# Causal attention in a fused transformer program: scores in four row tiles, and a key tile of a quarter of the size

## The chip, the cores and the metric

The program runs on one core of a Trainium2 chip, as one launch. The metric is device time in microseconds (us), the median of several runs. The engines are TensorE (PE, with its weight loads as PEld), VectorE (DVE), ScalarE (ACT), GpSimd (POOL) and the DMA queues of SyncE (SP).

## The reference

The reference is a chain of six blocks on x, shaped (32, 64, 128), with a context of (32, 1601, 128): cross attention, linear attention, a dense and a sparse feed-forward block, cross attention, linear attention, and a mixture of experts. What is changed lies in the third block, `_L0_ffn_ref`, and there in the causal attention of its dense path:

```python
q = (x @ wq).reshape(b, s, H, hd)        # H = 16 heads of hd = 8; s = 64 tokens, b = 32
k = (x @ wk).reshape(b, s, H, hd)
v = (x @ wv).reshape(b, s, H, hd)
scores = jnp.einsum('bqhd,bkhd->bhqk', q, k) / np.sqrt(hd).astype(np.float32)
scores = jnp.where(causal, scores, jnp.finfo(scores.dtype).min)
attn = jax.nn.softmax(scores, axis=-1)
o = jnp.einsum('bhqk,bkhd->bqhd', attn, v).reshape(b, s, d)
h = x + rmsnorm(o @ wo, attn_norm_w)
```

## The kernel before

The 2048 tokens are 16 tiles of 128 tokens, each tile two sequences of 64. `causal_attention` is one stage of the program, with a block for each engine; the stages `route` and `experts` stand before it and `feed_forward` behind it. It works in four groups of four token tiles (`GT = 4`), numbered 0 to 3; groups 0 to 2 are one loop body (`groups`), and group 3 stands behind the loop, without the steps that prepare a next group.

TensorE hands its results to the two reading engines through lanes: a `Lane` is a ring of PSUM banks of 512 columns with a count of full and a count of free banks. VectorE's lane has four banks, ScalarE's two. `Fill` waits for a free bank and writes it, `Take` waits for a full one and reads it. The order of the banks of a group is written out by hand in `V_ORDER` and `S_ORDER`, and every engine follows it.

All 16 heads of a token share the 128 partitions of qT and kT, 8 partitions for each head. For the scores of one head the other heads' partitions must not count, so `write_keys` (L1538) writes, for each sequence, a copy of its keys for every head, multiplied by a mask of that head's partitions: `keys` holds for each of 8 sequences 16 heads of 64 keys. A matmul of K=128 then gives 8 heads x 64 keys = 512 columns for 64 queries. Two matmuls, one for each sequence of the token tile, fill the two halves of the partitions of one bank; two banks hold the 16 heads of a tile. VectorE writes the keys of token tiles 0 to 2, GpSimd those of tile 3.

In a group the steps are:

- TensorE: scores of four tiles (L1583), k and q of the next group (L1561, L1562), then for each tile the transposes of the exponents (`turn_exps`, L1594) and the product with the values (`attend`, L1605), the transposes of one tile running ahead of the attend of the tile before; then the values of the next group (L1570), the transposes of o (L1629) and the output projection (L1636).
- VectorE: for each tile two takes of scores with the causal mask added (L1704) and a maximum (L1708); then k (L1719), and in turn the keys of a tile and `take_o` (L1713, L1714) of a tile, then the values (L1724) and the projection (L1743).
- GpSimd: for each tile the maximum is subtracted (L1545, a "shift"); then its keys.
- ScalarE: exponents (L1659), the copy of q (L1671), the copies of the transposed exponents (L1667, `take_exps`), the copy of the transposed o (L1686), squares for the norm.

Before the loop stands a prologue for group 0: k, q and values, with the keys.

Of the kernel before, what the change touches and what calls it, by code (L numbers as in the profile page):

```python
# [13 lines left out]
ALU = mybir.AluOpType  # L14
ACT = mybir.ActivationFunctionType
X = mybir.AxisListType.X

P = 128
B, S, D = 32, 64, 128
# [5 lines left out]
H, HD = 16, 8  # L25
# [61 lines left out]
def under(ap, n):  # L87

    return ap.unsqueeze(1).broadcast_to([ap.shape[0], n, ap.shape[1]])
# [404 lines left out]
def flat(ap):  # L494
    return ap.rearrange("p a b -> p (a b)")
# [14 lines left out]
class Fill:  # L510
# [5 lines left out]
    def __call__(self, matmuls):  # L516
        self.pe.wait_ge(self.lane.free, self.t.next())
        matmuls(self.lane.ps[:, self.k % self.lane.banks, :]).then_inc(self.lane.full, 1)
        self.k += 1

    def wait_emptied(self):

# [968 lines left out]
def causal_attention(nc, ident, t):  # L1491
# [4 lines left out]


    HV = HD + 1
    with ExitStack() as stack:
        m = Memory(nc, stack, "attn0")  # L1500
        xnT = m.sb("xnT", [P, GC])
        qT = m.sb("qT", [P, GC])
        kT = m.sb("kT", [P, GC])
        keys = m.sb("keys", [P, 2 * GT, H, S])
        vals = m.sb("vals", [P, 2 * GT, H, HV])
        sc = m.sb("scores", [P, GT, H, S])
        mx = m.sb("max", [P, GT, H])
# [7 lines left out]
        chain = m.sem("vector_chain")  # L1515
        xnT_ready = m.sem("xnT_ready")
        vals_preset = m.sem("vals_preset")
        keys_vector = m.sem("keys_vector")
        keys_pool = m.sem("keys_pool")
        scores_ready = m.sem("scores_ready")  # L1520
# [1 line left out]
        exps_ready = m.sem("exps_ready")  # L1522
        block = stack.enter_context(nc.Block())

        V_ORDER = ["s0", "s0", "s1", "s1", "s2", "s2", "s3", "s3", "k", "o0", "o1", "o2", "o3", "v", "v", "wo"]
        S_ORDER = ["q", "e0", "e0", "e1", "e1", "e2", "e2", "e3", "e3", "o"]
        VT, ST = len(V_ORDER), len(S_ORDER)
        PRE_V = 3
# [4 lines left out]

        def write_keys(eng, c):

            src = kT[:, c * P:(c + 1) * P].rearrange("p (b k) -> p b k", b=2).unsqueeze(2).broadcast_to([P, 2, H, S])
            of_head = t.own[:, :].rearrange("p (h d) -> p h d", d=HD)[:, :, 0].unsqueeze(1).unsqueeze(3)
            return eng.tensor_tensor(keys[:, 2 * c:2 * c + 2, :, :], src, of_head.broadcast_to([P, 2, H, S]), ALU.mult)  # L1538

        @block.gpsimd  # L1540
        def _(pool):
            def group_steps(it, is_last):
                for c in range(GT):
                    pool.wait_ge(scores_ready, it * GT + (c + 1))
                    pool.tensor_tensor(sc[:, c, :, :], sc[:, c, :, :], over(mx[:, c, :], S),  # L1545
                                       ALU.subtract).then_inc(shifted, 1)
                if not is_last:
                    pool.wait_ge(vl.free, it * VT + (v_at("k") + vl.banks))
                    write_keys(pool, 3).then_inc(keys_pool, 1)

            pool.wait_ge(vl.free, 1 + vl.banks)
            write_keys(pool, 3).then_inc(keys_pool, 1)
            groups(pool, lambda it: None, group_steps, lambda n: None)

        @block.tensor
        def _(pe):
            v, s = Fill(pe, vl), Fill(pe, sl)

            def queries_and_keys(g):
                pe.wait_ge(xnT_ready, g + 1)  # L1560
                v(lambda bank: pe.matmul(bank, t.wk[:, :], xnT[:, :], start=True, stop=True))  # L1561
                s(lambda bank: pe.matmul(bank, t.wq[:, :], xnT[:, :], start=True, stop=True))  # L1562

            def values():
                for i in range(2):
                    def fill(bank):
                        for j in range(4):
                            b = 4 * i + j
                            for half in range(2):
                                last = pe.matmul(bank[64 * half:64 * half + 64, j * D:(j + 1) * D],  # L1570
                                                 xnT[:, b * S:(b + 1) * S], t.wv[:, :], start=True, stop=True)
                        return last
                    v(fill)

            def scores(it, c):
                if c < GT - 1:
                    pe.wait_ge(keys_vector, it * (GT - 1) + (c + 1))
                else:
                    pe.wait_ge(keys_pool, it + 1)
                for half in range(2):  # L1580
                    def fill(bank):
                        for u in range(2):
                            last = pe.matmul(bank[64 * u:64 * u + 64, :], qT[:, c * P + 64 * u:c * P + 64 * u + 64],  # L1583
                                             flat(keys[:, 2 * c + u, half * 8:half * 8 + 8, :]), start=True, stop=True)
                        return last
                    v(fill)

            def turn_exps(it, c):
                pe.wait_ge(exps_ready, it * GT + (c + 1))
                pairs = ex[:, c, :, :].rearrange("p (j t) k -> p j (t k)", t=2)  # L1590
                for half in range(2):
                    def fill(bank):
                        for i in range(4):
                            last = pe.transpose(bank[:, i * P:(i + 1) * P], pairs[:, half * 4 + i, :], ident[:, :])  # L1594
                        return last
                    s(fill)
                return s.t.value() + sl.banks

            def attend(c, exT_ready):
                pe.wait_ge(sl.free, exT_ready)  # L1600

                def fill(bank):
                    for j in range(H // 2):
                        for u in range(2):
                            last = pe.matmul(bank[64 * u:64 * u + 64, j * 2 * HV:(j + 1) * 2 * HV],  # L1605
                                             exT[:, c % 2, j, 64 * u:64 * u + 64],
                                             flat(vals[:, 2 * c + u, 2 * j:2 * j + 2, :]), start=True, stop=True)
                    return last
                v(fill)

            def group_products(it, is_last):
                s.wait_emptied()
                for c in range(GT):
                    scores(it, c)
                if not is_last:
                    queries_and_keys(it + 1)
                ready = turn_exps(it, 0)
                for c in range(GT):
                    next_ready = turn_exps(it, c + 1) if c + 1 < GT else None
                    attend(c, ready)  # L1620
                    ready = next_ready
                o_ready = v.t.value() + vl.banks
                if not is_last:
                    values()
                pe.wait_ge(vl.free, o_ready)

                def fill(bank):
                    for c in range(GT):
                        last = pe.transpose(bank[:, c * P:(c + 1) * P], o[:, c, :], ident[:, :])  # L1629
                    return last  # L1630
                s(fill)
                s.wait_emptied()

                def fill(bank):
                    for c in range(GT):
                        last = pe.matmul(bank[:, c * D:(c + 1) * D], oT[:, c * P:(c + 1) * P], t.wo[:, :], start=True, stop=True)  # L1636
                    return last
                v(fill)

            def enter(it):  # L1640
                v.enter(it, VT)
                s.enter(it, ST)

            def leave(n):
                v.leave(n)
                s.leave(n)

            pe.wait_ge(t.attention_loaded, t.ATTENTION)
            queries_and_keys(0)
            values()  # L1650
            groups(pe, enter, group_products, leave)
# [47 lines left out]
        def _(dve):  # L1699
            take, step = Take(dve, vl), Chain(dve, chain)  # L1700

            def take_scores(it, c):
                for half in range(2):
                    take(lambda bank: dve.tensor_tensor(sc[:, c, half * 8:half * 8 + 8, :],  # L1704
                                                        bank.rearrange("p (h k) -> p h k", h=8),
                                                        under(t.causal[:, :], 8), ALU.add))
                take.wait_taken()
                dve.tensor_reduce(mx[:, c, :], sc[:, c, :, :], X, ALU.max).then_inc(scores_ready, 1)  # L1708

            def take_o(c):  # L1710
                def out_of(bank):
# [17 lines left out]
                write_keys(dve, c).then_inc(keys_vector, 1)  # L1729

            def group_steps(it, is_last):
                for c in range(GT):
                    take_scores(it, c)
                if not is_last:
                    take_k()
                for c in range(GT):
# [8 lines left out]
            prime(dve, vl, lambda: dve.memset(scratch[:, 1:2], 0.0))  # L1745
            dve.wait_ge(t.attention_loaded, t.ATTENTION)
            dve.tensor_copy(vals[:, :, :, HD], under(t.parity[:, :], 2 * GT)).then_inc(vals_preset, 1)
            take_k()
            for c in range(GT - 1):
                keys_of(c)  # L1750
# [825 lines left out]
```

## Time and profile before

| | us |
|---|---|
| median of 3 runs | 1790.73 |
| lowest and highest | 1782.14 and 1792.51 |
| profiled execution, its own time | 1789.68 |
| its span, first to last instruction | 1787.9 |

The mean granted clock of TensorE over the profiled execution is 0.922 of full speed. The stage of the change lies from about 386 to 519 us of the span. The views name times from the span's start; a line such as L1583 is a line of the kernel before, and a matmul in float32 stands in the trace as two records.

### The profile page before, as it was taken

The numbers are of one execution on the slowest core, as the hardware profiler recorded it, in microseconds if no ns is written. First come the engines' busy times: TensorE is split into PE (matmuls) and PEld (weight loads), VectorE is DVE, ScalarE is ACT, GpSimd is POOL, SyncE is SP. The second block draws the span as 40 slices with busy tenths as digits, with TensorE's granted clock in tenths as the row PEclk, the third lists the DMA queues.
The fourth block names the chain that finished last, engine by engine and source line by source line (L and its number), as shares of the span: only waits on it lengthen the run. The fifth ranks groups of instructions, "written<-read, shape, count | busy, mean of one in ns | idle before, by whom it ended". The sixth has DMA issues, their size and how long they took to land. (4 is left out here: it accounts for less than half of the span.)

```text
span 1787.9 us, 55555 instructions
## 1 busy us (share of the span) xinstructions
PE 1522.7 (85%) x23067; PEld 1052.7 (59%) x23067; DVE 1217.7 (68%) x3859; ACT 780.1 (44%) x1079; POOL 537.3 (30%) x344
## 2 busy tenths in 40 slices
PE   5887786978779569999999999999999999968537
PEld 3555454645445236767676666767676767744427
DVE  4555555678753658888787888788887878556513
ACT  2333212234333225656565656556565656510214
POOL 0001100015312235445353535444453535110044
PEclk9999886998769779999999999999999999989669
DMA  7797002000000512122221312122222212000275
GB/s 289 292 361 267 14 1 66 0 1 1 0 1 0 197 54 98 62 94 77 80 95 63 104 56 102 63 95 64 93 83 74 97 60 81 4 10 1 74 264 181
DMA packets 62821, 161.66 MB, mean 90 GB/s; under 512 B 12914, under 2 KB 33045, under 8 KB 62240
## 3 DMA queue, kind: packets, MB, share of 16 engines
q1 hardware_dynamic: 61088, 155.23, 24.7%
q8 instruction: 170, 2.79, 0.7%
q0 software_dynamic: 1504, 3.17, 0.5%
q14 instruction: 59, 0.48, 0.1%
HBM read 112.80 MB, written 6.66 MB: 67 GB/s over the span
## 5 line engine op out<-in xcount | busy, mean ns | idle before, releaser
L2342 ACT ACTIVATE xa_prob<-xa_ps_e,xa_key_fill 128x1024 f32<-128x1024 f32 (+1 forms) x416 | 458.5, 1113 | 366.3 <-PE xa_ps_e L2219 364.4
L2379 DVE CUSTOM_DVE_ANT_0 xa_junk<-xa_ps_s,xa_fill_row 128x512 f32<-128x512 f32 x768 | 490.4, 687 | 73.3 <-PE xa_ps_s L2181 35.0
L2219 PEld LDWEIGHTS xa_ps_e<-xa_qb,xa_keys 64*128 64x128 bf16 x9984 | 289.5, 95 | 115.5 <-issue 51.8
L2219 PE MATMUL xa_ps_e<-xa_qb,xa_keys 64*128 64x128 bf16 x9984 | 349.3, 217 | 9.3 <-DVE xa_qb L2403 8.6
L2232 PE MATMUL xa_ps_o<-xa_prob,xa_vals 128*32 128x192 f32 (+1 forms) x3328 | 203.9, 333 | 0.5 <-ACT xa_prob L2342 0.4
L2181 PE MATMUL xa_ps_s<-xa_keys,xa_qb_top 64*128 64x512 bf16 x768 | 148.2, 383 | 22.5 <-DVE xa_tops L2379 11.6
L2096 POOL TENSOR_TENSOR xa_k_rest<-xa_kf,xa_k_part 128x1601 f32<-128x1601 f32 x32 | 103.6, 3237 | 181.0 <-ACT xa_k_part L2318 181.0
L2126 POOL TENSOR_SCALAR xa_fill_row<-xa_mask_row 128x1601 f32<-128x1601 uint8 x32 | 48.9, 1529 | 309.3 <-DVE xa_top_parts L2396 298.0
L2160 PE MATMUL xa_ps_s<-xa_ctxT,xa_wkT 128*128 128x512 f32 (+1 forms) x256 | 123.8, 573 | 21.0 <-DMA xa_ctxT<-in_ctxT 21.0
L2365 DVE SCALAR_TENSOR_TENSOR xa_kf<-xa_ps_s,xa_bk,xa_mask_row 128x512 f32<-128x512 f32 (+1 forms) x128 | 80.6, 632 | 69.2 <-PE xa_ps_s L2160 69.0
L2166 PE MATMUL xa_ps_s<-xa_wvT,xa_ctxT 128*128 128x128 f32 (+1 forms) x832 | 124.6, 289 | 0.0
L2235 PEld LDWEIGHTS xa_ps_o<-xa_prob,xa_vals 128*32 128x32 f32 (+1 forms) x3328 | 108.3, 110 | 27.0
L2235 PE MATMUL xa_ps_o<-xa_prob,xa_vals 128*32 128x64 f32 (+1 forms) x3328 | 122.6, 219 | 0.0
L2166 PEld LDWEIGHTS xa_ps_s<-xa_wvT,xa_ctxT 128*128 128x128 f32 (+1 forms) x832 | 99.0, 187 | 22.3 <-DVE xa_vals L2414 8.4
L2101 POOL TENSOR_TENSOR xa_k_part<-xa_k_rest,xa_k_part 128x1601 bf16<-128x1601 f32 x32 | 104.0, 3251 | 24.1 <-issue 15.8
L2232 PEld LDWEIGHTS xa_ps_o<-xa_prob,xa_vals 128*32 128x32 f32 (+1 forms) x3328 | 70.8, 109 | 47.5 <-issue 31.7
L443 ACT ACTIVATE xa_prob<-xa_ps_s,xa_shift 128x512 f32<-128x512 f32 x64 | 37.2, 594 | 99.0 <-DVE xa_shift L474 99.0
L2413 DVE COPY xa_vals<-xa_ps_s 128x384 f32<-128x384 f32 (+1 forms) x128 | 61.3, 479 | 23.6 <-PE xa_ps_s L2166 21.6
L1538 POOL TENSOR_TENSOR attn_keys<-attn_kT,ffn_own 128x2048 f32<-128x2048 f32 x4 | 23.0, 5745 | 168.0 <-DVE attn_kT L1719 168.0
L325 PE MATMUL xa_ps_s<-xa_ctxT,xa_fold 128*64 128x512 f32 (+1 forms) x256 | 55.1, 578 | 17.4 <-DMA xa_ctxT<-in_ctxT_by_chunk 12.8
L2181 PEld LDWEIGHTS xa_ps_s<-xa_keys,xa_qb_top 64*128 64x128 bf16 x768 | 37.3, 94 | 50.1 <-DVE xa_tops L2379 43.5
L2160 PEld LDWEIGHTS xa_ps_s<-xa_ctxT,xa_wkT 128*128 128x128 f32 x256 | 40.5, 195 | 44.4 <-issue 19.9
(354 smaller groups left out, 2387.5 us busy)
## 6 DMA issues: line engine op xcount, KB each, us to landing
xa_keys<-xa_k_part SPq DMA_DIRECT2D x384, 100.1 KB, 2.5
xa_ctxT<-in_ctxT_by_chunk SPq DMA_DIRECT2D x16, 1601.0 KB, 9.5
xa_ctxT<-in_ctxT SPq DMA_DIRECT2D x32, 800.5 KB, 4.8
xa_ctx<-in_ctx SPq DMA_DIRECT2D x32, 768.0 KB
moe_weights<-in_L_ffn_w SPq DMA_DIRECT2D x23, 578.0 KB, 5.7
xa_mask_row<-in_mask_row SPq DMA_DIRECT2D x32, 200.1 KB, 5.1
xa_vals<-in_vals_row SPq DMA_DIRECT2D x2, 1664.0 KB, 11.5
moe_sorted_x<-moe_empty_row SPq DMA_DIRECT2D x1, 2967.0 KB
```

Source lines behind the costliest of these rows:

```text
L2096: pool.tensor_tensor(k_rest[:, :], kf[:, :], k_part[0][:, :], ALU.subtract).then_inc(rest_ready, 1)
L2101: pool.tensor_tensor(k_part[2][:, :], k_rest[:, :], k_part[1][:, :], ALU.subtract).then_inc(part_ready[2], 1)
L2160: pe.matmul(out[:, 0:w], wk[:, :], ctxT[x % 2][:, c:c + w], start=True, stop=True).then_inc(s_full, 1)
L2166: last = pe.matmul(out[0:r, (j % 4) * D:(j % 4 + 1) * D], ctxT[x % 2][:, j * P:j * P + r], wv[:, :], start=True, stop=True)
L2181: pe.matmul(ps_s[:, (k + t) % BANKS, 0:w], flat(qb_top[x % 2][rows, a, :, :]), keys[x % 3][rows, a, c:c + w], start=True, stop=True).then_ ...
L2219: last = pe.matmul(ps_e[0:r, k % 2, t, a * P:(a + 1) * P], keys[b % 3][rows, a, j * P:j * P + r], flat(qb[b % 2][i][rows, a, :, :]), start ...
L2232: pe.matmul(ps_o[32 * k:32 * k + 32, 0:3 * S], vals[b % 2][0:r, j, k, :], p[0:r, 3 * S * k:3 * S * (k + 1)], start=(j == 0), stop=(j == NC ...
L2235: last = pe.matmul(ps_o[32 * k:32 * k + 32, 3 * S:4 * S], vals[b % 2][0:r, j, 4 + k, :], p[0:r, (A_HEADS + k) * S:(A_HEADS + k + 1) * S], ...
L2342: act.activation(prob[u % 3][0:r, :], flat(ps_e[0:r, k % 2, :, :]), ACT.Exp, bias=key_fill[0:r, b, j:j + 1], scale=SCALE).then_inc(e_free, 1)
L2365: dve.scalar_tensor_tensor(out=kf[:, c:c + w], in0=src[:, 0:w], scalar=bk[:, 0:1], in1=mask_row[x % 2][:, c:c + w], op0=ALU.add, op1=ALU.m ...
L2379: dve.tensor_tensor_reduce(spare[:, 0:w], src[:, 0:w], fill_row[:, c:c + w], 1.0, -3.0e38, ALU.add, ALU.max, tops[:, PAIRS * t + a, piece: ...
L2413: dve.tensor_copy(dst[:, :, 0:4, 0:3 * HD], src[:, :, 0:cut].rearrange("p j (k d) -> p j k d", k=4))
```

## The change

- The partitions are taken as four row tiles of 32 (`ROW_TILES = 4`), each with four heads (`HP = 4`). `keys` holds for each sequence 4 copies in place of 16: copy h serves head h of every row tile. The mask `own4`, 128 x 4, is reduced once from `own` on VectorE; GpSimd waits for it with `own_ready`.
- A score matmul has K=32, M=64 and 256 columns (4 heads x 64 keys). A row tile writes a bank of its own; the first 256 columns of the bank belong to one token tile, the next 256 to the second. So two token tiles share four banks, and these are asked for together (`Fill.banks`).
- VectorE takes the four banks, each with four heads of two token tiles, and then forms the two maxima. The number of banks, takes and maxima in a group is as before.

```diff
+    def banks(self, n):
+        out = []
+        for _ in range(n):
+            self.pe.wait_ge(self.lane.free, self.t.next())
+            out.append(self.lane.ps[:, self.k % self.lane.banks, :])
+            self.k += 1
+        return out
...
-        keys = m.sb("keys", [P, 2 * GT, H, S])
+        own4 = m.sb("own4", [P, HP])
+        keys = m.sb("keys", [P, 2 * GT, HP, S])
...
-        V_ORDER = ["s0", "s0", "s1", "s1", "s2", "s2", "s3", "s3", "k", "o0", "o1", "o2", "o3", "v", "v", "wo"]
+        V_ORDER = [*["s0"] * ROW_TILES, *["s1"] * ROW_TILES, "k", "o0", "o1", "o2", "o3", "v", "v", "wo"]
...
-            src = kT[:, c * P:(c + 1) * P].rearrange("p (b k) -> p b k", b=2).unsqueeze(2).broadcast_to([P, 2, H, S])
-            of_head = t.own[:, :].rearrange("p (h d) -> p h d", d=HD)[:, :, 0].unsqueeze(1).unsqueeze(3)
-            return eng.tensor_tensor(keys[:, 2 * c:2 * c + 2, :, :], src, of_head.broadcast_to([P, 2, H, S]), ALU.mult)
+            src = kT[:, c * P:(c + 1) * P].rearrange("p (b k) -> p b k", b=2).unsqueeze(2).broadcast_to([P, 2, HP, S])
+            of_head = own4[:, :].unsqueeze(1).unsqueeze(3)
+            return eng.tensor_tensor(keys[:, 2 * c:2 * c + 2, :, :], src, of_head.broadcast_to([P, 2, HP, S]), ALU.mult)
...
+            pool.wait_ge(own_ready, 1)
             pool.wait_ge(vl.free, 1 + vl.banks)
             write_keys(pool, 3).then_inc(keys_pool, 1)
...
-            def scores(it, c):
-                if c < GT - 1:
-                    pe.wait_ge(keys_vector, it * (GT - 1) + (c + 1))
+            def scores(it, w):
+                if w == 0:
+                    pe.wait_ge(keys_vector, it * (GT - 1) + 2)
                 else:
+                    pe.wait_ge(keys_vector, it * (GT - 1) + (GT - 1))
                     pe.wait_ge(keys_pool, it + 1)
-                for half in range(2):
-                    def fill(bank):
-                        for u in range(2):
-                            last = pe.matmul(bank[64 * u:64 * u + 64, :], qT[:, c * P + 64 * u:c * P + 64 * u + 64],
-                                             flat(keys[:, 2 * c + u, half * 8:half * 8 + 8, :]), start=True, stop=True)
-                        return last
-                    v(fill)
+                banks = v.banks(ROW_TILES)
+                for i in range(2):
+                    c = 2 * w + i
+                    for r, bank in enumerate(banks):
+                        rows = slice(RT * r, RT * (r + 1))
                         for u in range(2):
+                            last = pe.matmul(bank[64 * u:64 * u + 64, i * HP * S:(i + 1) * HP * S],
+                                             qT[rows, c * P + 64 * u:c * P + 64 * u + 64], flat(keys[rows, 2 * c + u, :, :]),
+                                             start=True, stop=True)
+                        if i == 1:
+                            last.then_inc(vl.full, 1)
...
-            def take_scores(it, c):
-                for half in range(2):
-                    take(lambda bank: dve.tensor_tensor(sc[:, c, half * 8:half * 8 + 8, :],
-                                                        bank.rearrange("p (h k) -> p h k", h=8),
-                                                        under(t.causal[:, :], 8), ALU.add))
+            def take_scores(it, w):
+                for r in range(ROW_TILES):
+                    take(lambda bank: dve.tensor_tensor(sc[:, 2 * w:2 * w + 2, HP * r:HP * (r + 1), :],
+                                                        bank.rearrange("p (c h k) -> p c h k", c=2, h=HP),
+                                                        t.causal[:, :].unsqueeze(1).unsqueeze(1).broadcast_to([P, 2, HP, S]), ALU.add))
                 take.wait_taken()
-                dve.tensor_reduce(mx[:, c, :], sc[:, c, :, :], X, ALU.max).then_inc(scores_ready, 1)
+                for c in (2 * w, 2 * w + 1):
+                    dve.tensor_reduce(mx[:, c, :], sc[:, c, :, :], X, ALU.max).then_inc(scores_ready, 1)
...
+            heads = t.own[:, :].rearrange("p (r h d) -> p h r d", r=ROW_TILES, h=HP)[:, :, :, 0]
+            dve.tensor_reduce(own4[:, :], heads, X, ALU.add).then_inc(own_ready, 1)
+            dve.wait_ge(own_ready, 1)
             take_k()
```

## Rows read from the trace of the kernel before

**Rows 1.** Busy time by stretch, the four groups: length, busy by engine, granted clock.
```profile
401.30:429.30 28.00, 23.32 (x232) 14.95 (x232) 24.81 (x27) 9.32 (x14) 13.30 (x5) 0.80 0.00 1
429.30:459.40 30.10, 24.52 (x241) 15.30 (x240) 25.05 (x27) 12.51 (x24) 13.29 (x5) 0.84 0.00 0
459.40:489.81 30.41, 24.53 (x242) 15.05 (x241) 25.05 (x27) 12.51 (x24) 13.29 (x5) 0.84 0.00 0
489.81:517.85 28.04, 24.41 (x205) 16.29 (x204) 12.73 (x21) 10.21 (x21) 7.61 (x4) 0.68 0.00 1
```

**Rows 2.** Timeline of group 1, its scores: start, length, engine, line, operation.
```profile
429.30 8.42 PE L1583 MATMUL attn_vector_lane<-attn_keys,attn_qT 128*64 128x512 f32 x32
...
431.33 0.69 DVE L1704 TENSOR_TENSOR attn_scores<-attn_vector_lane,ffn_causal 128x512 f32<-128x512 f32 x1 [1.12 <-PE attn_vector_lane L1583]
...
433.35 1.22 DVE L1708 TENSOR_REDUCE attn_max<-attn_scores 128x16 f32<-128x1024 f32 x1
...
434.48 1.28 DVE L1704 TENSOR_TENSOR attn_scores<-attn_vector_lane,ffn_causal 128x512 f32<-128x512 f32 x2
```

**Rows 3.** L1538: durations (ns min/median/max) on VectorE, then busy time within group 1.
```profile
L1538 DVE TENSOR_TENSOR attn_keys<-attn_kT,ffn_own x12: 2278/3495/5773, 390.5 to 482.5; 128x2048 f32<-128x2048 f32 x12
...
429.30:459.40 30.10, 11.05 (x3) 5.73 (x1) 0.84 0.00 0
```

**Rows 4.** Timeline of TensorE at the end of group 1.
```profile
448.58 1.07 PE L1570 MATMUL attn_vector_lane<-ffn_wv,attn_xnT 128*64 128x128 f32 x16
...
452.27 1.80 PE L1570 MATMUL attn_vector_lane<-ffn_wv,attn_xnT 128*64 128x128 f32 x16 [2.62 <-DVE attn_o L1714]
...
455.53 1.11 PE L1629 MATMUL attn_scalar_lane<-all_ident,attn_o 128*128 128x128 f32 x4 [1.45 <-DVE attn_o L1714]
...
457.40 2.07 PE L1636 MATMUL attn_vector_lane<-ffn_wo,attn_oT 128*128 128x128 f32 x8 [0.76 <-ACT attn_oT L1686]
```

**Rows 5.** Busy time and granted clock (third number from the end) by stretch.
```profile
387.62:391.05 3.43, 3.40 (x4) 1.18 (x4) 1.28 (x2) 0.00 (x0) 0.55 (x1) 0.50 0.03 5
429.30:432.00 2.70, 2.70 (x9) 0.85 (x10) 1.36 (x2) 1.61 (x9) 0.00 (x0) 0.50 0.00 0
437.66:449.65 11.99, 11.25 (x182) 8.89 (x180) 11.85 (x10) 7.66 (x12) 10.83 (x4) 1.00 0.00 0
452.55:459.40 6.85, 4.64 (x28) 3.62 (x24) 3.97 (x7) 0.60 (x1) 0.00 (x0) 0.50 0.00 0
489.81:493.45 3.64, 3.64 (x11) 1.18 (x12) 1.38 (x2) 1.28 (x8) 0.00 (x0) 0.50 0.01 2
503.70:513.97 10.27, 9.25 (x114) 8.43 (x112) 2.19 (x8) 3.94 (x7) 1.11 (x1) 0.50 0.01 2
```

**Rows 6.** Timeline, GpSimd's last shift of group 1.
```profile
441.99 1.90 POOL L1545 TENSOR_TENSOR attn_scores<-attn_scores,attn_max 128x1024 f32<-128x1024 f32 x1 [0.55 <-DVE attn_max L1708]
```

**Rows 7.** Groups of instructions, shapes apart: union of busy time, mean ns of one.
```profile
L2219 PE MATMUL xa_ps_e<-xa_qb,xa_keys 64*128 64x128 bf16 x9216 | 322.1, 217 | 9.3 <-DVE xa_qb L2403 8.6 <-ACT xa_prob L2342 0.6
...
L889 PE MATMUL la_vector_lane<-la_qkv,la_ones 64*64 64x128 f32 x64 | 7.0, 295 | 0.0
```

**Rows 8.** Timeline, TensorE's blocks while the granted clock is 0.50.
```profile
389.49 1.81 PE L1562 MATMUL attn_scalar_lane<-attn_xnT,ffn_wq 128*128 128x512 f32 x2
...
422.17 1.98 PE L1570 MATMUL attn_vector_lane<-ffn_wv,attn_xnT 128*64 128x128 f32 x16 [2.20 <-DVE attn_o L1714]
...
505.95 1.90 PE L1605 MATMUL attn_vector_lane<-attn_vals,attn_expsT 128*64 128x18 f32 x32
507.78 1.97 PE L1594 MATMUL attn_scalar_lane<-all_ident,attn_exps 128*128 128x128 f32 x8
```

**Rows 9.** Timeline of VectorE in the prologue.
```profile
389.73 0.69 DVE L1719 COPY attn_kT<-attn_vector_lane 128x512 f32<-128x512 f32 x1 [2.48 <-PE attn_vector_lane L1561]
390.46 10.18 DVE L1538 TENSOR_TENSOR attn_keys<-attn_kT,ffn_own 128x2048 f32<-128x2048 f32 x3
...
401.76 0.67 DVE L1704 TENSOR_TENSOR attn_scores<-attn_vector_lane,ffn_causal 128x512 f32<-128x512 f32 x1
```

More of the change, by code:

```diff
@@ L1498, in causal_attention @@
     HV = HD + 1
+    ROW_TILES = 4
+    HP = H // ROW_TILES
+    RT = P // ROW_TILES
     with ExitStack() as stack:
@@ L1517, in causal_attention @@
         vals_preset = m.sem("vals_preset")
+        own_ready = m.sem("own_ready")
         keys_vector = m.sem("keys_vector")
@@ L1612, in group_products @@
                 s.wait_emptied()
-                for c in range(GT):
-                    scores(it, c)
+                for w in range(GT // 2):
+                    scores(it, w)
                 if not is_last:
@@ L1731, in group_steps @@
             def group_steps(it, is_last):
-                for c in range(GT):
-                    take_scores(it, c)
+                for w in range(GT // 2):
+                    take_scores(it, w)
                 if not is_last:
```

## The prediction

> **What bounds the kernel now.** The program runs one stage after another on one core, so a change inside `causal_attention` is worth what that stage loses. I first cut the trace into this stage's groups and read busy time by engine: four groups of 28.0, 30.1, 30.4 and 28.0 us, and in the first three VectorE is busy for about 25 us of each, in the last for 12.7 [rows 1]. TensorE shows 24 us too, but the timeline says what that is worth: in a group's first 8.4 us it feeds VectorE's score takes [rows 2], later it waits. So in groups 0 to 2 VectorE is nearest to the bound.
>
> Next, what VectorE does there. Its share of `write_keys` (L1538) is 11.05 us for three writes of 2048 elements, though one alone takes 2.28 us: the others stretch to 5.77 beside GpSimd's own write of 5.73 [rows 3]. They stand between the `take_o` steps, so the second bank of values waits 2.62 us for a PSUM bank [rows 4], and the group's end (transposes of o, output projection) slips behind them.
>
> Last, the granted clock of TensorE by stretch, because the tail of a group is many small matmuls. It is 0.50 (1.2 GHz) at the start of a group and rises to 1.00 (2.4 GHz) 2.7 us after the scores begin, stays there to the end of the attend matmuls, and is 0.50 again from the values on; in the last group it falls at 503.7 and stays down through 10.3 us of transposes and attend matmuls [rows 5]. The rises each follow an unbroken run of long matmuls: k and q (3.4 us), or scores (2.7 and 3.6 us) [rows 5].
>
> **The change, part by part.** Times below are from a group's first score matmul, s; now s is 429.30 for group 1.
>
> *Keys.* 512 elements a write in place of 2048. A quarter of 2.28 us is 0.57; I take 0.69, the plain 128x512 take of [rows 2]. Beside GpSimd's quarter (1.43 us) one may stretch by 2.5 times, to 1.7. Per group VectorE loses 11.05 - 3 x 0.69 = 9.0 us. GpSimd's write ends about s+16.4 and nobody needs it before the next group.
>
> *Takes and maxima.* Eight takes of 512 elements at 0.64 (1.28 for two) and four reduces at 1.22 remain [rows 2]. The order changes: four takes, then two maxima. First take at s+2.03, as now (429.30 to 431.33), takes to 4.6, maxima at 5.9 and 7.1, then 10.95 and 12.2; now 5.3 and 12.6. GpSimd's shifts take 1.90 each; the fourth ends at 14.85, now 14.6 (441.99 + 1.90) [rows 2, 6]. So the scores themselves win nothing: +0.3.
>
> *Matmuls.* 32 of K=32, 256 columns in place of 16 of K=128, 512 columns. Do eight tiles run at once? The fp32 64-row, 64-column tiles of L889 are 64 records of 295 ns in 7.0 us of union, and the bf16 64-row tiles 9216 records of 217 ns in 322 [rows 7], so tiles on different rows do overlap. With all eight overlapped a pair of token tiles streams 4 x 256-column passes: by the 0.85 us that TensorE now needs per 512-column pass at 1.2 GHz (1.81 for two, [rows 8]) that is 1.7 us at 1.2 GHz and 0.85 at 2.4. If only two overlap, as now, it is four times that, 6.8 and 3.4. I take 1.8 and 0.95, near the rows; the first full bank then comes at s+2.0, or s+1.1 at 2.4 GHz. Doubled weight loads hide beside them.
>
> *The wait for four banks.* `banks(4)` lets no matmul of the second pair start before the fourth take, at s+4.7. Behind that wait stand k and q of the next group and the first transposes. k starts once the first take of pair two is done (7.75).
>
> *Consequence: gaps.* TensorE is busy 0 to 1.8, 4.7 to 6.4 and from 7.8. Today's unbroken 8.4 us of scores, during which the clock rose, is gone. The tail's price depends on the clock:
> - 2.4 GHz from k or q on: the values start about s+20.2 (now 19.3, 448.58; 0.3 from the shifts and 0.5 because `exps(2)` now waits for its shift before ScalarE takes the next transposes). Values 2.1 and transposes 0.55 follow without a wait; then copy and hand-over 0.8 and projection 1.05, which are half of the 1.11 and 2.07 they take now at 1.2 GHz [rows 4]. The next group starts at 24.7 to 25.1, and its first bank comes 0.9 earlier: 24.0 in all.
> - 1.2 GHz throughout: q ends at 11.4. Then four transpose blocks of 1.97 and four attends of 1.90 back to back [rows 8] end at 26.9, values 2 x 1.98 [rows 8], transposes 1.1, copy 0.8, projection 2.07 [rows 4]: 34.5. The values are a 3.9 us run; if they lift the clock the rest gives 2.4 back, which I weigh at 0.4: 33.5.
>
> So a group costs 24.0 or 33.5, against 30.1. Which one, only the clock decides.
>
> *Prologue.* Three writes take 10.18 us before the values are taken, and the first take is at 401.76 [rows 9]. After the change 3 x 0.69 + 1.0 for one stretched write, two takes at 0.64: s at 394.9 with the clock at 2.4 GHz after the values, first take at 396.0: -5.8 (a slow clock there: -4.9). The `own4` reduce is hidden in the wait for k (VectorE idle 2.48 us before 389.73 [rows 9]); without that cover it is about 0.2.
>
> *Last group.* Neither k and q nor keys: at 1.2 GHz transposes and attends from s+9.0, bound by TensorE with the same row prices, end at 24.9; transposes, copy, projection give 29.45 against 28.04 [rows 1]: +1.4 (from -0.7 if the clock holds to +3.7).
>
> **Sum.** From first take to first take the three groups now take 28.00 + 2.03 - 0.46 = 29.57, 30.10 and 30.41: 90.1 [rows 1, 2, 9]. What can lift the clock in a group is k and q: an unbroken run of 3.7 us at 1.2 GHz, about as long as the 2.7 to 3.6 ahead of the rises here, but with a pause of 1.4 before it that those did not have. That is nearly an even chance; I give each group 0.4 for the fast clock. None of three: 100.5, chance 0.22; one: 91.0, 0.43; two: 81.5, 0.29; three: 72.0, 0.06. The likeliest is one: +0.9 - 5.8 + 1.4 = -3.5. Against the profiled execution's own 1789.7 us that is 1786.2. The median of the runs shown is 1790.7, 1.0 above it; the three runs lie 0.6% apart, and a change under 1% can hardly be told from none here. I forecast 1786: no change.
>
> **The rivals.**
> 1. *The clock stays low (slower).* All three groups at 33.5: +10.4 - 5.8 + 1.4 = +6.0, 1796; with 34.5 each and the dearer last group, 1801. It takes over where k and q no longer lift the clock. For it: 10.3 us of transposes and attends at 0.50 in the last group lifted nothing [rows 5]. Against it: k and q alone did lift it at 391.05 [rows 5]. The Trainium skill, TensorE: Matmul & The Clock Gate, section "A second HAM failure mode: psum-queue depth-cycling", states that cycling through PSUM banks can leave pauses between groups of matmuls, frequent enough for the clock to swing between its levels; by that rule this rival is what happens. The trace agrees so far that pauses of TensorE precede each fall; it has no group with the new pauses.
> 2. *The clock recovers in two or three groups (faster).* -8.6 - 4.4 = -13.0, 1777; for three -18.1 - 4.4 = -22.5, 1767. For it: from 437.66 to 449.65 a mix of k, q, transposes and attends held 1.00 once it was there [rows 5]. Against it: in the last group that mix lost it at 503.7.
> 3. *The row tiles do not overlap.* Then the change does not do what it says: a pair takes 3.4 us at 2.4 GHz and the keys shrink all the same. TensorE streams with one pause of 1.5 us, so the clock holds in the tail. The fourth shift ends about 4.0 later than now (18.6), the tail needs 8.6 from there (exponent, transposes, copy and attend of the last tile 4.1, values 2.1, the rest 2.4): 27.2 a group, -8.5 for three. The first bank needs 2.1 us in place of 1.1, so the prologue gives -4.6, and the last group about 0: 1777. Against it: [rows 7].
>
> **How the numbers follow.** Forecast (one fast group) 0.38, rival 1 0.19, rival 2 0.31, rival 3 0.08, anything else 0.04 (the chances by group, scaled for the last two). The range from 1769 to 1799 holds the forecast, nearly all of rival 1, rival 3 and rival 2 but for its best end. Faster by over 1% means under 1772.8: three fast groups, and the lower edges of two fast groups and of rival 3, 0.14. Slower by over 1% (over 1808.6) is out of reach of every priced case: 0.03. Within 1%: 0.83.
>
> **What would show it.** In the changed trace: VectorE's L1538 at 0.6 to 0.7 us and about 2 us per group; score records doubled, their union under 2 us per pair; a pause of TensorE of some 2 to 3 us between the pairs; `take_o` right behind the attends and no wait of the values for a bank. The clock must fall to 0.50 during the scores of each group; groups with 1.00 from q on must last about 24, those at 0.50 about 33, with transpose blocks near 1.97 us. I am wrong if the clock holds through the scores (all groups near 24), if a score pair takes over 3 us, or if shifts and maxima end later than 15 us after s for another reason, such as slower takes in the new layout.

## The result, and the profile after

| | before | after |
|---|---|---|
| median, us | 1787.56 (1782.14 to 1792.51, 4 runs) | 1767.26 (1763.11 to 1770.19, 4 runs) |
| profiled span, us | 1787.9 | 1763.1 |
| mean granted clock | 0.922 | 0.926 |

The ratio is 0.9885, 95% interval 0.9844 to 0.9927: 20 us less. I had forecast 1786, within 1% of before. What came is the far end of rival 2, three groups with the clock back at 2.4 GHz: 1767.

First the groups, each from its first score take to the next group's, the last to the end of its output projection: length, then busy time and instructions of TensorE, its weight loads, VectorE, ScalarE and GpSimd, then the granted clock.

```profile
394.45:418.76 24.31, 18.70 (x272) 13.24 (x272) 16.58 (x27) 13.15 (x30) 8.97 (x5) 0.86 0.01 1
418.76:442.87 24.11, 18.50 (x273) 13.23 (x272) 16.79 (x27) 12.56 (x25) 8.97 (x5) 0.86 0.00 0
442.87:466.95 24.08, 18.38 (x272) 13.29 (x272) 16.91 (x27) 12.70 (x26) 8.97 (x5) 0.86 0.00 0
466.95:493.76 26.81, 20.12 (x206) 16.82 (x204) 11.77 (x20) 9.22 (x15) 7.52 (x4) 0.53 0.01 1
```

Against [rows 1], VectorE loses 8.3 us a group (25.05 to 16.79) and each of the first three groups, from first take to first take, 5.3 to 6.3: 29.57, 30.10 and 30.4 have become 24.31, 24.11 and 24.08. The last group is at 0.53, near 1.2 GHz.

The keys, which were 2278 to 5773 ns a write [rows 3], and VectorE's prologue, which answers to [rows 9] (start, length, engine, line, operation):

```profile
L1552 DVE TENSOR_TENSOR attn_keys<-attn_kT,attn_own x12: 679/770/1529, 389.3 to 458.1; 128x512 f32<-128x512 f32 x12
```
```profile
388.61 0.69 DVE L1740 COPY attn_kT<-attn_vector_lane 128x512 f32<-128x512 f32 x1 [2.52 <-PE attn_vector_lane L1576]
389.33 2.74 DVE L1552 TENSOR_TENSOR attn_keys<-attn_kT,attn_own 128x512 f32<-128x512 f32 x3
...
394.45 0.69 DVE L1724 TENSOR_TENSOR attn_scores<-attn_vector_lane,ffn_causal 128x512 f32<-128x512 f32 x1 [1.18 <-PE attn_vector_lane L1602]
```

TensorE in group 1, which answers to [rows 2, 4]:

```profile
417.64 1.12 PE L1602 MATMUL attn_vector_lane<-attn_keys,attn_qT 32*64 32x256 f32 x32 [0.89 <-DVE ffn_proj L1764]
421.30 2.02 PE L1602 MATMUL attn_vector_lane<-attn_keys,attn_qT 32*64 32x256 f32 x32 [2.54 <-DVE attn_scores L1724]
424.28 2.08 PE L1576 MATMUL attn_vector_lane<-attn_xnT,ffn_wk 128*128 128x512 f32 x2 [0.96 <-DVE attn_scores L1724]
426.15 1.62 PE L1577 MATMUL attn_scalar_lane<-attn_xnT,ffn_wq 128*128 128x512 f32 x2
...
436.41 1.95 PE L1585 MATMUL attn_vector_lane<-ffn_wv,attn_xnT 128*64 128x128 f32 x32
438.28 0.66 PE L1649 MATMUL attn_scalar_lane<-all_ident,attn_o 128*128 128x128 f32 x4
439.70 1.15 PE L1656 MATMUL attn_vector_lane<-ffn_wo,attn_oT 128*128 128x128 f32 x8 [0.76 <-ACT attn_oT L1706]
```

The 8.42 us of scores have become 1.12 and 2.02, with pauses of 0.89, 2.54 and 0.96 that name VectorE as releaser. At the end of the group the 2.62 us in which the values waited for a bank are gone. And the clock, cut where it changes, which answers to [rows 5]:

```profile
396.90:403.20 6.30, 5.25 (x36) 2.30 (x37) 6.23 (x9) 2.52 (x3) 3.92 (x3) 0.50 0.00 0
403.50:420.70 17.20, 13.16 (x237) 10.94 (x235) 9.54 (x20) 10.12 (x22) 4.75 (x3) 0.99 0.01 2
420.90:427.00 6.10, 4.73 (x35) 2.07 (x36) 6.03 (x8) 1.75 (x3) 3.76 (x2) 0.50 0.00 0
427.40:444.30 16.90, 13.37 (x237) 10.94 (x235) 9.66 (x19) 9.72 (x22) 5.17 (x3) 1.00 0.00 0
...
468.50:493.70 25.20, 20.05 (x204) 16.82 (x204) 10.22 (x18) 9.04 (x13) 7.52 (x4) 0.50 0.01 1
```

In each group the clock falls 1.4 to 2.2 us after the first take, in the pause between the score pairs, and in the first three it is back 8.4 to 9.0 us after it, while q runs. Only the last group, which has no k and q, stays at 0.50 to its end.

The sum closes. The three groups give 90.1 - 72.5 = 17.6; the prologue, from the stage's first instruction to the first take, 15.31 - 9.20 = 6.1; the last group takes 26.02 to 26.81, -0.8. That is 22.9 of the 24.8 us between the spans; 1.2 more lie ahead of the stage and 0.7 behind it. The start of the stage moves between 384.9 and 392.8 us in the traces of this study with nothing changed ahead of it, so below I compare groups within the stage, and the whole time by its interval.

### The profile page after: what moved, and what is told of

It is laid out like the page before. It is cut to its first block and busy times, and to the rows that moved or that the text cites. A ratio compares the mean times of both kernels' runs of the same rounds, so it can differ in the third digit from the quotient of the medians.

```text
span 1763.1 us, 55813 instructions
## 1 busy us (share of the span) xinstructions
PE 1496.4 (85%) x23195; PEld 1046.8 (59%) x23195; DVE 1185.6 (67%) x3860; ACT 780.4 (44%) x1079; POOL 519.8 (29%) x344
## 5 line engine op out<-in xcount | busy, mean ns | idle before, releaser
L2205 PE MATMUL xa_ps_s<-xa_keys,xa_qb_top 64*128 64x512 bf16 x768 | 147.9, 382 | 22.5 <-DVE xa_tops L2403 11.5
L2184 PE MATMUL xa_ps_s<-xa_ctxT,xa_wkT 128*128 128x512 f32 (+1 forms) x256 | 123.7, 572 | 22.0 <-DMA xa_ctxT<-in_ctxT 21.6
L2259 PEld LDWEIGHTS xa_ps_o<-xa_prob,xa_vals 128*32 128x32 f32 (+1 forms) x3328 | 108.3, 110 | 26.8
L2125 POOL TENSOR_TENSOR xa_k_part<-xa_k_rest,xa_k_part 128x1601 bf16<-128x1601 f32 x32 | 104.0, 3251 | 22.9 <-issue 14.7
L2184 PEld LDWEIGHTS xa_ps_s<-xa_ctxT,xa_wkT 128*128 128x128 f32 x256 | 40.6, 195 | 45.3 <-issue 20.2
L2403 DVE DVE_READ_ACCUMULATOR2_ANT xa_tops<- 128x1 f32 x768 | 63.7, 83 | 0.0
```

The source lines that it names most:

```text
L2125: pool.tensor_tensor(k_part[2][:, :], k_rest[:, :], k_part[1][:, :], ALU.subtract).then_inc(part_ready[2], 1)
L2184: pe.matmul(out[:, 0:w], wk[:, :], ctxT[x % 2][:, c:c + w], start=True, stop=True).then_inc(s_full, 1)
L2205: pe.matmul(ps_s[:, (k + t) % BANKS, 0:w], flat(qb_top[x % 2][rows, a, :, :]), keys[x % 3][rows, a, c:c + w], start=True, stop=True).then_ ...
L2259: last = pe.matmul(ps_o[32 * k:32 * k + 32, 3 * S:4 * S], vals[b % 2][0:r, j, 4 + k, :], p[0:r, (A_HEADS + k) * S:(A_HEADS + k + 1) * S], ...
L2403: dve.tensor_tensor_reduce(spare[:, 0:w], src[:, 0:w], fill_row[:, c:c + w], 1.0, -3.0e38, ALU.add, ALU.max, tops[:, PAIRS * t + a, piece: ...
```

## The experiments

Each theory's letter belongs to the expectation that it stands in. Groups are measured as above. Where before is named in a ratio, it ran beside the experiment on the same chip.

**1. The changed kernel once more.**

> The changed kernel again, for its clock in another execution. Theory K (in every group the unbroken run of k and q lifts TensorE's granted clock, whatever the moment): 1.00 from about q on in groups 0 to 2, three groups near 24.1 us, 1763 to 1770 us in all. Rival L (luck: a rise in 0.4 of the groups): one or two groups near 24 us, the others near 33.5 us, 1776 to 1790 us.

Measured: 1764.35 us, ratio 0.9867 (0.9848 to 0.9887); groups 25.21, 24.03, 24.94. The clock came back in all three, 9.7, 8.4 and 11.7 us after the first take. This time it also rose in the last group, at 482.4:

```profile
471.75:492.26 20.51, 12.78 (x205) 10.83 (x204) 11.77 (x20) 8.90 (x15) 7.53 (x4) 0.83 0.01 2
476.00:482.00 6.00, 2.92 (x13) 2.55 (x14) 5.35 (x7) 3.09 (x4) 4.99 (x3) 0.50 0.00 0
482.50:492.20 9.70, 8.18 (x159) 7.10 (x157) 2.20 (x8) 5.41 (x9) 1.60 (x1) 1.00 0.01 2
```

So one kernel's last group takes 26.81 or 20.51 us, 6.3 apart, by whether the clock rises in it. That it rises in the other three is no accident of one execution.

**2. A pause between k and q.** q waits for the third maximum.

```diff
                 v(lambda bank: pe.matmul(bank, t.wk[:, :], xnT[:, :], start=True, stop=True))
+                if pause is not None:
+                    pe.wait_ge(scores_ready, pause)
                 s(lambda bank: pe.matmul(bank, t.wq[:, :], xnT[:, :], start=True, stop=True))
```

> The changed kernel, but q waits for the third maximum, so that k and q are no unbroken run. If they lift the clock (K) it now stays at 0.50 through the transposes and attends: groups of 34 to 36 us against 24.1, about 30 us more in all, near 1797 us. If the clock is not decided by them, or is worth little in the tail, the wait itself costs q 0.6 to 1.5 us in each group: groups of 25 to 26 us, near 1771 us.

Measured: 1776.14 us, ratio 0.9921 (0.9893 to 0.9949); groups 26.27, 26.52, 26.93, last 26.81. TensorE in group 1, and the clock around the rise:

```profile
433.67 2.08 PE L1576 MATMUL attn_vector_lane<-attn_xnT,ffn_wk 128*128 128x512 f32 x2 [1.83 <-DVE attn_scores L1726]
436.79 2.07 PE L1579 MATMUL attn_scalar_lane<-attn_xnT,ffn_wq 128*128 128x512 f32 x2 [1.05 <-DVE attn_max L1731]
438.65 3.60 PE L1616 MATMUL attn_scalar_lane<-all_ident,attn_exps 128*128 128x128 f32 x16
442.18 1.11 PE L1627 MATMUL attn_vector_lane<-attn_vals,attn_expsT 128*64 128x18 f32 x32
```
```profile
432.00:441.40 9.40, 6.69 (x17) 3.37 (x17) 7.12 (x9) 4.01 (x6) 8.39 (x5) 0.50 0.00 0
442.00:455.50 13.50, 11.01 (x223) 9.33 (x221) 6.30 (x15) 6.65 (x18) 0.00 (x0) 1.00 0.00 0
```

The theory that only an unbroken run of k and q lifts the clock fell. With the run broken, the clock still rose in every group, 13 to 15 us after the first take, amid the transposes, and the group cost 2 to 3 us more, not the 10 to 12 expected; the whole time lies between the two forecasts.

**3. k and q moved behind the attends.** Then nothing but transposes and attend matmuls follows the scores' pauses; the key writes follow k.

```diff
-        V_ORDER = [*["s0"] * ROW_TILES, *["s1"] * ROW_TILES, "k", "o0", "o1", "o2", "o3", "v", "v", "wo"]
-        S_ORDER = ["q", "e0", "e0", "e1", "e1", "e2", "e2", "e3", "e3", "o"]
+        V_ORDER = [*["s0"] * ROW_TILES, *["s1"] * ROW_TILES, "o0", "o1", "o2", "o3", "k", "v", "v", "wo"]
+        S_ORDER = ["e0", "e0", "e1", "e1", "e2", "e2", "e3", "e3", "q", "o"]
...
                 if not is_last:
+                    queries_and_keys(it + 1)
                     values()
```

> The changed kernel, but k and q of the next group are computed after the attend matmuls instead of between scores and transposes, and the key writes follow there, so that in a group nothing but transposes and attend matmuls stands between the scores' pauses and the values. Theory T (TensorE becomes the bound at 1.2 GHz, so it runs without pauses, and any such stretch lifts the clock): the clock rises amid the transposes and attends of each group, groups of 24.5 to 26 us, 1766 to 1771. Theory K (k and q are what lifts it): granted clock 0.50 from the scores to k and q, the attends end 24 us after the first take as in the changed kernel's last group, k, keys, values and projection take 7 to 8 more: groups of 31 to 32 us, 1787 to 1790.

Measured: 1779.93 us, ratio 0.9953 (0.9934 to 0.9973). The groups, then the stretches at one clock:

```profile
398.32:430.82 32.50, 25.69 (x272) 19.40 (x272) 17.09 (x27) 13.62 (x31) 9.06 (x5) 0.63 0.00 1
430.82:456.40 25.58, 17.87 (x272) 13.80 (x272) 17.09 (x28) 12.52 (x25) 9.07 (x5) 0.87 0.00 0
456.40:488.96 32.56, 25.67 (x272) 19.46 (x272) 17.08 (x28) 12.92 (x26) 9.07 (x5) 0.63 0.00 0
488.96:509.46 20.50, 12.88 (x205) 10.90 (x204) 11.76 (x20) 8.89 (x15) 7.52 (x4) 0.83 0.01 2
401.10:424.40 23.30, 20.61 (x198) 15.44 (x192) 10.84 (x19) 8.82 (x14) 8.61 (x5) 0.50 0.01 1
...
435.10:441.40 6.30, 3.33 (x15) 2.94 (x16) 5.33 (x7) 3.14 (x5) 5.29 (x4) 0.50 0.00 0
```

TensorE around the late rise of group 0:

```profile
416.89 3.61 PE L1625 MATMUL attn_vector_lane<-attn_vals,attn_expsT 128*64 128x18 f32 x64
420.43 2.08 PE L1576 MATMUL attn_vector_lane<-attn_xnT,ffn_wk 128*128 128x512 f32 x2
422.30 1.91 PE L1577 MATMUL attn_scalar_lane<-attn_xnT,ffn_wq 128*128 128x512 f32 x2
424.14 2.23 PE L1585 MATMUL attn_vector_lane<-ffn_wv,attn_xnT 128*64 128x128 f32 x32
```

In groups 0 and 2 the clock did not rise during 15 us of transposes and attends with hardly a pause (0.31 us); it rose behind k and q at their new place, 4.3 us after k began and as the values started. Those groups cost 32.5. In group 1 the clock rose amid the transposes at 441.8, and the group cost 25.6; in the last group, which has no k and q, it rose at 499.8, and the group cost 20.5. So theory K holds in two groups of three and theory T in one. With k and q behind the attends a group of one and the same loop body can take either price; with k and q ahead of the transposes no trace here shows the dear one. (The 32.5 has k, q and the key writes in its tail, so it is not the forecast's 33.5 term by term.)

**4. The clock held up.** Throw-away matmuls into a spare bank in TensorE's pauses: four after the first score pair and two after the second; in the last group four, three, and three more among the transposes.

```diff
+            def spin(n):
+                for _ in range(n):
+                    pe.matmul(spare[:, :], t.wq[:, :], t.xnT[:, 0:GC], start=True, stop=True)
...
                     scores(it, w)
+                    spin(4 if w == 0 else 3 if is_last else 2)
```

> The changed kernel with idle-time matmuls into a bank that nobody reads: four between the score pairs, two after them, some in the last group. The granted clock should stay at 1.00 in the whole stage. Groups 0 to 2: k and q 1.8 us shorter, but ScalarE's exponents set the pace, so 23.5 to 24.1 us each; the last group 25.5 to 27 us against 28.5 or so. In all 2 to 4 us less than the changed kernel, near 1764 us. If the clock were of little worth in the tail, the last group would stay above 28 us.

Measured: 1758.51 us, ratio 0.9832 (0.9806 to 0.9858).

```profile
419.30:443.16 23.86, 21.43 (x285) 14.52 (x285) 17.27 (x28) 12.63 (x25) 8.97 (x5) 1.00 0.00 0
...
467.10:488.49 21.39, 19.90 (x225) 12.69 (x224) 11.77 (x20) 8.90 (x15) 7.53 (x4) 1.00 0.01 2
```

At 1.00 throughout, a group takes 23.9 against 24.1: the fall in the scores, which ends while q runs, costs 0.1 to 0.5 us. In the last group it costs 26.8 - 21.4 = 5.4; the expected gain there was smaller (25.5 to 27 us). The throw-away matmuls have a price of their own in that group, as experiment 1, whose clock rose without them, took 20.51.

**5. The kernel before with a quarter of its key writes.** In the loop only heads 0 to 3 get new keys, so the scores of the other twelve use the keys of group 0; the prologue and the score matmuls are as before.

```diff
-            src = kT[:, c * P:(c + 1) * P].rearrange("p (b k) -> p b k", b=2).unsqueeze(2).broadcast_to([P, 2, H, S])
+            src = kT[:, c * P:(c + 1) * P].rearrange("p (b k) -> p b k", b=2).unsqueeze(2).broadcast_to([P, 2, n, S])
```

> The kernel before (K=128 matmuls, its order of banks), but in the loop only the copies of 4 of 16 heads are rewritten; the other 12 keep the keys of group 0, so part of the scores is not computed. It takes the shorter key writes alone. If these carry the gain: groups 1 to 3 start 23.5 to 24.5 us apart, 16 to 19 us less than before, near 1770 us (the prologue is as before). If the row tiles and the order of the takes are needed for it: groups over 27 us, over 1780 us.

Measured: 1762.67 us, ratio 0.9847 (0.9805 to 0.9888).

```profile
405.74:429.61 23.87, 22.66 (x238) 13.62 (x236) 17.89 (x29) 9.38 (x15) 9.08 (x5) 0.89 0.01 1
429.61:451.93 22.32, 20.82 (x242) 13.36 (x240) 18.01 (x27) 12.52 (x25) 9.08 (x5) 1.00 0.00 0
451.93:474.26 22.33, 20.83 (x242) 13.36 (x240) 18.02 (x28) 12.52 (x25) 9.08 (x5) 1.00 0.00 0
474.26:495.26 21.00, 17.01 (x200) 11.30 (x196) 12.04 (x20) 10.04 (x21) 7.62 (x4) 0.95 0.00 1
```

Less key time alone takes 26.6 us off the four groups (116.1 to 89.5), more than expected, where the change takes 16.8. Of the 26.6, 21.6 lie in the first three groups and 5.0 in the last, which writes no keys; there it is the clock that differs. With the order of scores of before, whose 32 score records run for 7.09 us without a pause in group 1, the clock stays at 1.00 from 411.2 to 493.1. So in the first three groups the new order of scores costs 4.0 us (72.5 against 68.5; 5.7 in the trace of experiment 1), and in the last 5.8 when the clock stays down there (26.8 against 21.0) and nothing when it rises (20.5 in experiment 1). The change returns 6.1 in the prologue, where this kernel, like before, still writes all its keys.

**6. The changed kernel with the old key time.** Each key write has a throw-away one ahead of it, of the size of the other twelve heads (one more `tensor_tensor` into a spare tile in `write_keys`).

> The changed kernel, but every key write is followed by a throw-away write of the size of the other twelve heads, so VectorE and GpSimd spend the old time on keys while scores and their order are the new ones. Theory M: the gain is gone: groups of 30 to 32 us, about 1790 (1785 to 1797). Rival R (the row-tile scores give something by themselves): 28 us a group or less, 1780 or less.

Measured: 1803.96 us, ratio 1.0075 (1.0039 to 1.0111).

```profile
435.53:465.94 30.41, 21.62 (x272) 14.94 (x272) 25.53 (x30) 12.74 (x25) 14.78 (x6) 0.72 0.00 0
...
496.44:523.25 26.81, 20.12 (x204) 16.83 (x204) 11.75 (x20) 9.05 (x13) 7.53 (x4) 0.50 0.00 1
```

The gain is gone: groups of 30.4 to 30.5 with VectorE at 25.5, as in [rows 1]. The median is above the expected range. In the trace, whose own time is 1795.84, the two kinds of write take VectorE 12.05 us a group, where 11.05 went before, and the stage is 4.5 us longer than before. The ten executions ran from 1786.07 to 1811.47 us, at mean granted clocks from 0.920 down to 0.905, the longest at the lowest; where those above the traced one lost their clock no trace shows.

**7. Bank by bank.** The scores ask for one bank and fill it with one row tile.

```diff
-                banks = v.banks(ROW_TILES)
-                for i in range(2):
+                for i, r in [(i, r) for r in range(ROW_TILES) for i in range(2)]:
...
+                    if i == 0:
+                        bank, = v.banks(1)
```

> The changed kernel, but the scores ask for one PSUM bank at a time and fill it with one row tile alone, so row tiles no longer run side by side, the four-bank wait is gone and TensorE streams with fewer pauses. Theory M (the gain is the shorter key writes; the pauses, the low clock and the wait for four banks behind the output projection's take are a cost of the new order): groups of about 23.1 us in place of 24.1, the last group 21.7 in place of 26.8, so about 1757. Rival R (overlapping row tiles are part of what makes the groups short, since 32 matmuls take 1.12 us): without the overlap a bank takes 0.86 us and the pair 3.4, groups of 25 to 26, about 1770.

Measured: 1755.77 us, ratio 0.9811 (0.9783 to 0.9840); groups 23.49, 23.70, 23.79, last 20.50. The groups won 0.3 to 0.8, less than the 1.0 expected; the clock still fell in each group and rose in all four. The edit takes away the wait for four banks, but not the overlap of row tiles that its expectation wanted gone: where banks are free, the next row tile starts beside the one before. Records of score matmuls under way in 0.3 us, with TensorE first and its weight loads behind, are 18 in the first pair, while three row tiles run, and 6 in the fourth bank, which waits for the projection's take; the changed kernel has 24:

```profile
470.60:470.90 0.30, 0.30 (x18) 0.26 (x12) 1.00 0.00 0
471.50:471.80 0.30, 0.30 (x6) 0.15 (x4) 1.00 0.00 0
...
417.90:418.20 0.30, 0.30 (x24) 0.26 (x16) 1.00 0.00 0
```

So rival R is not tested here. Experiment 8 lets two row tiles run at a time, and its groups are no longer for it; what a kernel without any overlap of row tiles would take no run shows.

**8. Two banks at a time, and the transposes of o between the two banks of values.**

```diff
+                        banks = v.banks(2)
+                    for r, bank in enumerate(banks, 2 * half):
...
-                    values()
+                    values([0])
...
                 s(fill)
+                if not is_last:
+                    values([1])
                 s.wait_emptied()
```

> The changed kernel, but the row tiles run two at a time in two banks, so that a group's scores need not wait for the take of the projection before them (0.89 us of TensorE), and the transposes of o come between the two banks of values. Theory M: 0.9 and 0.7 us less a group, 22.5 in place of 24.1, about 1759; the clock still falls in each group and the last group is as it was. Rival S (VectorE's takes and maxima, GpSimd's shifts and ScalarE's exponents set the whole group): no difference, 24.1 a group, 1764.

Measured: 1763.13 us, ratio 0.9852 (0.9824 to 0.9880); groups 22.82, 23.18, 23.22, last 26.81. In the timeline of TensorE the scores follow the projection without the 0.89 us:

```profile
439.20 1.16 PE L1659 MATMUL attn_vector_lane<-ffn_wo,attn_oT 128*128 128x128 f32 x8
440.29 2.05 PE L1603 MATMUL attn_vector_lane<-attn_keys,attn_qT 32*64 32x256 f32 x32
```

The three groups won 3.3 us of the expected 4.8: rival S fell. In the whole time this hardly shows: the profiled span is 1761.2 against 1763.1, with a stage whose first matmul starts 2.2 us later (388.68 against 386.45).

**9. Experiments 8 and 4 together.** Throw-away matmuls fitted to the shorter pauses: one after the first pair, one between the banks of the second, then as before.

> The kernel with two banks at a time and the transposes of o between the values, with throw-away matmuls into a spare bank in TensorE's idle time in the scores and in the last group's transposes. Theory M: the clock stays at 1.00 through the stage, groups of 22.3 us, last group 21.4 in place of 26.8: about 1753. If the throw-away matmuls stand in the way of banks that come free early, groups of 23 to 24 and 1757; if the clock is worth nothing beside the order, 1759.

Measured: 1748.93 us, ratio 0.9784 (0.9759 to 0.9809), the lowest time of this study.

```profile
392.86:415.33 22.47, 21.90 (x284) 14.69 (x288) 16.89 (x28) 13.51 (x32) 8.97 (x5) 1.00 0.01 1
...
437.55:459.77 22.22, 21.77 (x284) 14.44 (x283) 17.07 (x27) 12.62 (x25) 8.97 (x5) 1.00 0.00 0
459.77:481.35 21.58, 20.21 (x236) 12.92 (x236) 11.76 (x20) 9.94 (x21) 7.52 (x4) 1.00 0.01 2
```

Groups of 22.2 to 22.5, as in experiment 5, and the short prologue besides: what the new order cost in the groups is won back.

## Why the prediction was wrong, step by step

- **The bound.** Right: VectorE's key time set groups 0 to 2. Taking it away alone took 21.6 us off them (experiment 5), giving it back alone undid the change (experiment 6).
- **Keys.** 9.0 us off VectorE a group were forecast, 8.5 measured: in group 1 the three writes take 2.52 us, not 2.07.
- **Row tiles.** They overlap: 1.12 us a pair at 2.4 GHz and 2.02 at 1.2, against 0.95 and 1.8. Rival 3 is out.
- **Four banks.** The pause of 2.5 us came as forecast. Not forecast was that the four banks hold the projection's bank too, so that the scores wait 0.89 us for its take.
- **Price of a group with the clock back at k and q.** 24.0 forecast, 24.1 to 24.3 measured. Two parts of its sum were off against each other: the values start 18.8 us after the first score matmul, not 19.3 (20.2 less the 0.9 for the earlier first bank), and the rest takes 5.3, not 4.7, of which 0.89 are the wait for the projection's take. That the total fits is in part luck.
- **Prologue and last group.** -5.8 forecast, -6.1 measured; +1.4 forecast, +0.8 measured. The terms that the forecast names for the last group (9.0, four times 1.97 and 1.90, 1.1, 0.8, 2.07) add up to 28.4, though, and not to its 29.45. And the bound of -0.7 for a last group with the clock up was wrong: 20.5 against 26.0 before is -5.5.
- **The step that failed: "I give each group 0.4 for the fast clock".** In the six traces of this study in which four-bank, two-bank or bank-by-bank scores are followed by k and q and the clock falls (after, experiments 1, 2, 6, 7, 8), it rose in 18 groups of 18, 8.4 to 14.6 us after the first take, whether it had fallen 6.3 us before that take or up to 4.8 behind it. Where, in these traces and that of experiment 3, the stretch after the fall has no k and q ahead of its transposes, it rose in 4 of 10: the last groups of experiments 1, 3 and 7 and group 1 of experiment 3. These are counts from one trace of each kernel and two of the changed one. My 0.4 is the second number, of stretches that lack what lifts the clock here. I had also multiplied the chances of three groups that all run the same order of work, as if they were three separate questions, so the range left out the very case that came. The reason that I gave for the doubt, a pause ahead of k that the earlier rises did not have, was wrong in the trace of before: the clock rose at 391.05, and k follows a pause of 3.02 us there. That one row with k and q after a pause had spoken for the rise:

```profile
387.65 2.05 PE L1561 MATMUL attn_vector_lane<-attn_xnT,ffn_wk 128*128 128x512 f32 x2 [3.02 <-ACT attn_xnT L1692]
```

- **The two-valued price.** The forecast gave a group 24.0 or 33.5. Measured were values between as well: 24.9 to 26.9 us in five groups of experiments 1 and 2, where the clock rose later or fell again before the next group's first take. 32.5 came only in experiment 3, with k and q out of the way. In the forecast's own terms the low-clock sum is 34.8 and not 34.5 (26.9 + 3.96 + 1.1 + 0.8 + 2.07); the slip of 0.3 changes no conclusion.
- **Rival 1** took up a rule of the Trainium skill, TensorE: Matmul & The Clock Gate, section "A second HAM failure mode: psum-queue depth-cycling": cycling through banks leaves pauses that make the clock swing. By the trace it does swing, down and up in each of the three groups. But the rival was a clock that stays low, and a swing also brings it back: it costs 0.1 to 0.5 us a group here, and 5.4 in the last, where the clock stayed down (experiment 4), so the rival's 1796 did not follow from it.

Left open: what it is in k and q that lifts the clock, since with a pause between them it still rose, only later, and why 4 stretches of 10 recovered without them. The traces show one thing that these four share: their clock fell 3.9 to 4.2 us after the first take, behind the second score pair. In the six others it fell 1.3 to 2.5 us after the first take, 5.5 after it (experiment 8) or 5.5 before it (experiment 6). That the moment of the fall decides is not shown; no run moved it alone.

## What to carry to other kernels

Ask first which writes the bounding engine loses and test that alone: here the shorter keys were the whole gain in the groups, and the matmul order that came with them took 4.0 to 5.7 us of 21.6 back in the first three, and up to 5.8 more in the last. When a change puts pauses into TensorE's work, look in the trace at what follows the pause; rows of a stretch with other work behind it don't give the chance. Groups that run the same loop body are no separate draws, though they need not come out alike (25.6 and 32.5 in experiment 3). A wait for several PSUM banks at once includes the slowest reader of any of them (0.89 us here); asking for fewer at a time, moving the transposes of o and filling the remaining pauses was together worth 2 us a group.

## What the runs showed of the hardware

- With twice the tiles side by side, twice the work took the same time. Eight 32x64 fp32 tiles: 16 matmuls of 256 columns (32 records) in 1.12 us at 2.4 GHz, 2.02 at 1.2. Four tiles of the same size: 8 matmuls in 1.09 us at 2.4 GHz (experiment 9):

```profile
417.24 1.09 PE L1606 MATMUL attn_vector_lane<-attn_keys,attn_qT 32*64 32x256 f32 x16
418.26 1.12 PE L1637 MATMUL attn_spare<-ffn_xnT,ffn_wq 128*128 128x512 f32 x2
```

- In the last group of the changed kernel TensorE was busy for 20.05 of 25.2 us, from 468.5 to 493.7, and its granted clock stayed at 0.50.
- The same last group of the same kernel took 20.51 us in one execution and 26.81 in another; the rows differ in the granted clock, 0.83 against 0.53.
